# Rope rounded one tile later, attention without counting events, and the causal mask of the maximum pass added by a matmul

### What is the reference?

```python
x = x + s * g                        # end of block 0
xn = _layernorm(x)
q = (xn @ Wq.T)  # 32 heads of 16;   k, v = xn @ Wk.T, xn @ Wv.T   # 8 heads of 16
q = q * cos + _rotate_half(q) * sin  # the same for k (rope)
scores = einsum('bhgtd,bhkd->bhgtk', qg, k) / sqrt(16)
scores = where(causal, scores, finfo.min)
ctx = einsum('bhgtk,bhkd->bhgtd', softmax(scores), v)
s = ctx @ Wo.T
w_gu, w_d = dequantised 4-bit weights          # 512 x 2752 and 1376 x 512
g = silu(einsum(silu(xn @ w_gate) * (xn @ w_up), w_d))
return x + s * g
```

### What was edited?

Five places. (1) ScalarE's rounding of a rope tile and VectorE's subtraction for it come one tile later; the dequantised pieces 4 and 5 of the first step are made one or two tiles earlier, one of them in other banks. (2) The scales of FFN step 1 are fetched before the last stores of q and k are waited for, and TensorE waits for them inside the second product, no longer ahead of the first. (3) The semaphores that only counted (`item_seen`, `diag_seen`) go. (4) An item with the diagonal gets a second matmul in the same bank, of a float32r identity with a 128 x 128 float32r mask, on its last 128 columns. (5) VectorE then takes the maximum of every item with the plain reduction.

```diff
-        MADE = {(1, 2): 0, (2, 0): 1, (2, 2): 2, (3, 0): 3, (3, 2): 4, (3, 4): 5}
-        ROWS = {(1, 2): 0, (2, 1): 1, (2, 3): 2, (3, 1): 3, (3, 3): 4, (3, 5): 5}
+        MADE = {(1, 2): 0, (2, 0): 1, (2, 2): 2, (3, 0): 3, (3, 1): 4, (3, 3): 5}
+        ROWS = {(1, 2): 0, (2, 1): 1, (2, 3): 2, (3, 1): 3, (3, 2): 4, (3, 4): 5}
...
             def scales(s):
-                if s > 0:
-                    sp.wait_ge(w_ready, 6 * s + 1)
+                if s > 1:
+                    sp.wait_ge(w_ready, 6 * (s - 1) + 1)
...
+            scales(1)
             for r in range(CHUNKS * ROT - HALVES + 1, CHUNKS * ROT):
                 stored(r)
             for s in range(LAST):
-                scales(s + 1)
+                if s > 0:
+                    scales(s + 1)
...
                     act.activation(qf[:, m % 2], bank[:, 2 + m % 2], ACT.Copy).then_inc(qf_ready, 1)
-                    if m >= 1:
-                        round_rope(c, m - 1)
+                    if m >= 1 and c * ROT + m >= 2:
+                        round_rope(c * ROT + m - 2)
...
                     dve.tensor_tensor(qc[:, r % 2], bank[:, 4 + r % 2], qc[:, r % 2], ALU.add).then_inc(rope_ready, 1)
-                    dve.wait_ge(qh_ready, r + 1)
-                    dve.tensor_tensor(ql[:, r % HALVES], qc[:, r % 2], qh[:, r % HALVES].bitcast(F32), ALU.subtract).then_inc(ql_ready, 1)
+                    if r > 0:
+                        low_rope(r - 1)
...
-                if at + w == (q + 1) * P:
-                    dve.sem_inc(item_seen, 1)
-                    dve.tensor_tensor_reduce(sc, sc, mask[:, CH - w:CH], 1.0, LEAST, ALU.add, ALU.max,
-                                             mx[:, u, h % 2, h // 2, q:q + 1]).then_inc(spare_free, 1)
-                else:
-                    dve.tensor_reduce(mx_first[:, h % 2, h // 2, q:q + 1], sc, AX.X, ALU.max).then_inc(spare_free, 1)
+                into = mx[:, u] if at + w == (q + 1) * P else mx_first[:, :, :, :]
+                dve.tensor_reduce(into[:, h % 2, h // 2, q:q + 1], sc, AX.X, ALU.max).then_inc(spare_free, 1)
...
             def body(s, b):
-                pe.wait_ge(sz_in, 32 * (s + 2))
                 gate_up(s, b, 0, 0)
 
                 def first_piece():
                     pe.wait_ge(h_ready, tile(s, b, 0, 0) + 3)
+                    pe.wait_ge(sz_in, 32 * (s + 2))
                     piece(s + 1, b, *PIECES[0])
...
-                pe.matmul(spare_bank(number)[:, 0:w], qst[u][0:M_ROW, h // 2, q * P:q * P + P],
-                          kst[u][0:M_ROW, h % 2, at:at + w], start=True, stop=True).then_inc(spare_ps, 1)
+                last = at + w == (q + 1) * P
+                mm = pe.matmul(spare_bank(number)[:, 0:w], qst[u][0:M_ROW, h // 2, q * P:q * P + P],
+                               kst[u][0:M_ROW, h % 2, at:at + w], start=True, stop=not last)
+                if last:
+                    mm = pe.matmul(spare_bank(number)[:, w - P:w], ident_r[:, :], mask_r[:, :], start=False, stop=True)
+                mm.then_inc(spare_ps, 1)
```

More of the change, by code:

```diff
@@ L828 @@
 LOADED = 8 * 16
-LEAST = -3.0e38
 SPARE = 3
@@ L925, in layer1 @@
         hh, hl = place("hh", [P, 2, CH], F32R, 193), place("hl", [P, 2, CH], F32R, 197)
-        ident, mask = place("ident", [P, P], F32, 203.5), place("mask", [P, CH], F32, 204)
+        ident, mask = place("ident", [P, P], F32, 203.5), place("mask", [P, P], F32, 204)
+        mask_r, ident_r = place("mask_r", [P, P], F32R, 204.5), place("ident_r", [P, P], F32R, 205)
         mt = place("mt", [HG * QB, STACKS, P], F32R, 206)
@@ L963, in layer1 @@
         const_in, cleared = sem("const_in"), sem("cleared")
-        item_seen, diag_seen = sem("item_seen"), sem("diag_seen")
         qk_in = [sem(f"qk_in{u}") for u in range(STACKS)]
@@ L989, in rope, with row_banks @@
             return c * ROT + k
-        def row_banks(s, n):
-            return (6, 7) if s == 0 else (2 * (n % 2), 2 * (n % 2) + 1)
+        def row_banks(s, b, n):
+            if s == 0:
+                return (0, 1) if (b, n) == (1, 1) else (6, 7)
+            return 2 * (n % 2), 2 * (n % 2) + 1
         def piece_number(s, b, n):
@@ L1246, in _ @@
                         pool.wait_ge(exp_done, n * NC + c + 1)
-                        pool.sem_inc(diag_seen, 1)
                         p = prob[:, c // 2 % 2, c % 2 * 2:c % 2 * 2 + 2, span(h, k):span(h, k) + P]
@@ L1267, in _ @@
             act.dma_start(ident[:, :], ident_d).then_inc(const_in, 16)
-            act.dma_start(mask[:, :], mask_d).then_inc(const_in, 16)
+            act.dma_start(mask[:, :], mask_d[:, CH - P:]).then_inc(const_in, 16)
             act.dma_start(fixed[:, :, :], fixed_d).then_inc(const_in, 16)
@@ L1307, in _, with round_rope @@
             high_parts(0, range(TPC))
-            def round_rope(c, k):
-                r = rope(c, k)
+            def round_rope(r):
                 act.wait_ge(rope_ready, r + 3)
@@ L1331, in _ @@
                             high_parts(c + 1, (m - 2, m - 1))
+            round_rope(CHUNKS * ROT - 1)
             act.wait_ge(q_free, CHUNKS * ROT)
@@ L1428, in piece @@
                     src, into = qw[:, 0], [flat(a[s % 2][:, k])[0:rows] for a in (wdh, wdl)]
-                scale_bank, zero_bank = (v3(bank[:, k]) for k in row_banks(s, n))
+                scale_bank, zero_bank = (v3(bank[:, k]) for k in row_banks(s, b, n))
                 dve.tensor_scalar(v3(wq[:, :]), v3(src), lane_shift[0:rows, 0:1], 15, ALU.logical_shift_right,
@@ L1526, in low_parts, with low_rope @@
                                       xth[:, :, at:at + P].bitcast(F32), ALU.subtract).then_inc(xtl_ready, 1)
+            def low_rope(r):
+                dve.wait_ge(qh_ready, r + 1)
+                dve.tensor_tensor(ql[:, r % HALVES], qc[:, r % 2], qh[:, r % HALVES].bitcast(F32), ALU.subtract).then_inc(ql_ready, 1)
             def values(c):
@@ L1571, in _ @@
                             pick(0, 1)
+            low_rope(CHUNKS * ROT - 1)
             values(CHUNKS - 1)
@@ L1635, in _ @@
             dve.wait_ge(const_in, 48)
+            dve.tensor_copy(mask_r[:, :], mask[:, :])
+            dve.tensor_copy(ident_r[:, :], ident[:, :])
             clear(0)
@@ L1690, in piece @@
                 number = piece_number(s, b, n)
-                scale_bank, zero_bank = (bank[:, k] for k in row_banks(s, n))
+                scale_bank, zero_bank = (bank[:, k] for k in row_banks(s, b, n))
                 pe.wait_ge(hot_ready, number + 1)
-                pe.wait_ge(w_ready, number + (1 if n == 0 or s == 0 else 0))
+                pe.wait_ge(w_ready, number + (1 if n == 0 or s == 0 and number < 4 else 0))
+                if s == 0 and number == 4:
+                    pe.wait_ge(v_ready, CHUNKS)
                 if kind == "gu":
```

### What does the profiler show before the change?

The page is one execution under the profiler, slowest core; times in us unless marked ns, Lnnn a source line. Parts: engine busy times, 40 slices in busy tenths (PEclk is TensorE's granted clock), DMA queues, the critical chain, the costliest instruction groups (busy, mean ns, idle before and its releaser), DMA issues.

```text
span 1491.6 us, 20742 instructions
## 1 busy us (share of the span) xinstructions
PE 1350.5 (91%) x6642; PEld 928.8 (62%) x6642; DVE 1063.0 (71%) x2495; ACT 619.0 (41%) x859; POOL 334.7 (22%) x387
## 2 busy tenths in 40 slices
PE   3788998982988699999999997999999999999998
PEld 2566776761766577777777764555555555555467
DVE  6887977774777455555554576888888888888547
ACT  4643755442432111111111110566666666666662
POOL 2653567441322000000000000222212222212221
PEclk9978998985999899999999995999999999999999
DMA  6111200005333100000100050111112132221002
GB/s 217 54 36 49 85 0 29 0 29 182 109 120 110 61 21 22 22 24 20 36 8 16 5 96 1 33 33 33 33 38 58 36 90 61 62 62 33 2 29 85
DMA packets 45171, 76.15 MB, mean 51 GB/s; under 512 B 9556, under 2 KB 16804, under 8 KB 45076
## 3 DMA queue, kind: packets, MB, share of 16 engines
q1 hardware_dynamic: 43086, 73.36, 17.8%
q10 hardware_dynamic: 1990, 1.62, 0.4%
HBM read 55.67 MB, written 19.01 MB: 50 GB/s over the span
## 4 chain that ended last, share of the span: by engine, by line
PE 61%; DVE 6%; issue 3%; ACT 2%; DVEq 1%; ACTq 1%; DMA 0%; POOL 0%; POOLq 0%; SPq 0%
PE d_bank L1827 12%; PE d_bank L37 10%; PE d_bank L1867 9%; PE d_bank L39 9%; PE d_bank L38 9%; PE d_bank L1851 9%; DVE d_bank L1586 1%; PE d_bank L1875 1%; DVE mx_first L1589 1%; DVEq L1592 1%; PE d_bank L1696 1%; DVE hl L1449 0%; DVE hs L1446 0%; DVE ql L1558 0%; ACT hh L1348 0%
## 5 line engine op out<-in xcount | busy, mean ns | idle before, releaser
L1384 ACT ACTIVATE prob<-d_bank 128x1024 f32<-128x1024 f32 (+3 forms) x384 | 303.2, 811 | 220.5 <-PE d_bank L1851 216.4
L1586 DVE CUSTOM_DVE_ANT_0 d_bank<-d_bank,mask 128x128 f32<-128x128 f32 (+3 forms) x512 | 247.4, 503 | 61.1 <-PE d_bank L1827 54.9
L1827 PE MATMUL d_bank<-kst,qst 96*128 96x512 f32 (+3 forms) x768 | 268.5, 390 | 6.2 <-DVE mx_first L1589 3.1
L1827 PEld LDWEIGHTS d_bank<-kst,qst 96*128 96x128 f32 x768 | 145.5, 193 | 154.0 <-DVE mx L1586 56.4
L1851 PE MATMUL d_bank<-qst,kst 98*128 98x512 f32 (+3 forms) x768 | 210.5, 357 | 0.5 <-ACT prob L1384 0.5
L1249 POOL TENSOR_SCALAR_AFFINE_SELECT prob<-prob 128x256 f32<-128x256 f32 x256 | 104.4, 408 | 458.3 <-ACT prob L1384 456.8
L1589 DVE TENSOR_REDUCE mx_first<-d_bank 128x1 f32<-128x512 f32 x256 | 176.2, 688 | 17.8 <-PE d_bank L1827 13.1
L1867 PE MATMUL d_bank<-prob,vst 128*32 128x512 f32 (+3 forms) x1536 | 164.5, 500 | 1.2 <-POOL prob L1249 1.2
L1340 ACT ACTIVATE hs<-d_bank 128x512 f32<-128x512 f32 (+1 forms) x44 | 26.3, 598 | 311.7 <-PE d_bank L39 311.7
L37 PE MATMUL d_bank<-xtl,wgh 128*128 (+1 forms) x352 | 141.2, 401 | 11.2 <-DMA zz<-z_gu_scr 11.2
L1851 PEld LDWEIGHTS d_bank<-qst,kst 98*128 98x128 f32 x768 | 129.7, 191 | 18.7 <-ACT prob L1384 8.2
(11 more groups left out here) (256 smaller groups left out, 2429.2 us busy)
## 6 DMA issues: line engine op xcount, KB each, us to landing
wst<-L_ffn_w SPq DMA_DIRECT2D x8, 1024.0 KB, 6.6
qst<-q_scr SPq DMA_DIRECT2D x32, 256.0 KB, 4.6
qw<-L_ffn_qweight_gu SPq DMA_DIRECT2D x40, 128.0 KB, 2.6
xb<-L_attn_x SPq DMA_DIRECT2D x4, 1024.0 KB, 6.7
x_d<-xb SPq DMA_DIRECT2D x4, 1024.0 KB, 4.3
xb<-x_d SPq DMA_DIRECT2D x4, 1024.0 KB, 6.4
q_scr<-qh SPq DMA_DIRECT2D x16, 256.0 KB
q_scr<-ql SPq DMA_DIRECT2D x16, 256.0 KB
```

The lines of the kernel that those rows point to most:

```text
L1384: act.activation(prob[:, c // 2 % 2, c % 2 * 2:c % 2 * 2 + 2, lo:], score_bank[c % 2][:, :, lo:], ACT.Exp, scale=D ** -0.5).then_inc(exp_d ...
L1586: dve.tensor_tensor_reduce(sc, sc, mask[:, CH - w:CH], 1.0, LEAST, ALU.add, ALU.max, mx[:, u, h % 2, h // 2, q:q + 1]).then_inc(spare_free, 1)
L1827: pe.matmul(spare_bank(number)[:, 0:w], qst[u][0:M_ROW, h // 2, q * P:q * P + P], kst[u][0:M_ROW, h % 2, at:at + w], start=True, stop=True ...
```

### How fast was the old version?

| | before |
|---|---|
| time, median of 3 | 1494.02 us |
| profiled execution, its own time | 1493.29 us |
| its span | 1491.6 us |
| TensorE (PE) busy | 1350.5 us, 91%, 6642 matmuls |
| VectorE (DVE) busy | 1063.0 us, 71%, 2495 instructions |
| ScalarE (ACT) busy | 619.0 us, 41% |
| GpSimd (POOL) busy | 334.7 us, 22% |
| share of PE in the chain that ended last | 61% |

### What was expected?

The prediction took TensorE to set the pace in attention, with some slack, and its start to bound the FFN. From 1494 us, 13 us off ahead of and at the FFN plus 26 us in attention gave 1507 us, range 1482 to 1530.

### Did it help?

Slower: a run takes 1.3% more time than it did.

The changed kernel took 1511.43 us (median of 4, 1510.06 to 1516.47) where the kernel before took 1493.92 (median of 4). The ratio is 1.0127, 95% interval 1.0097 to 1.0156: slower by 19 us (14 to 23).

The account below looks back on a forecast made before the run.

Parts of the forecast that it names:

- earlier scales and later rounding of rope: Ahead of the FFN and in the rope stage: both moves together take 13 us off.
- The stop at the start of the FFN: TensorE waits there for the last store of k, then two scale fetches; fetching ahead of the stores starts it 5.7 us earlier.
- Rope's later rounding: Rope stage: VectorE waits 0.7 us for ScalarE at each of 20 tiles, 14 us; hiding it, perhaps half on the path.
- The counting events: In attention: the counting events lie off the path, so removing them adds nothing to the sum.
- A short matmul: TensorE in attention: 128 columns with own weights take 0.115 us, 3.7 us a group, 59 us in all without slack.
- About half of the added 59 us: Attention: bubbles and VectorE's bank hand-back 0.14 us earlier hide half the added matmuls; 1.6 us a group, 26 us, show.
- 3.4 us of bubbles a group: TensorE in attention: 31.6 us a group less an estimated 28.2 us of work, mostly short waits for a bank or exp.
- The way to the other side: Attention: if VectorE's hold on spare banks sets the pace, attention stays 31.6 us a group, 1481 us; faster by over 0.5%: 0.2.

### Why was the prediction right in its total and wrong in two of its steps?

Forecast were 1507 us, range 1482 to 1530, with a chance of 0.6 for slower by over 0.5%. Measured were 1511.4 us, slower by 1.27% (0.97 to 1.56). The main cause is the mask's matmul: without its 512 instances the changed kernel took 1466.6 us, with them 1511.4, 45 us more, or 0.088 us each, on an engine that has hardly any room in attention. The clock of TensorE is no rival: the mean granted clock was 0.952 in the profiled execution before and 0.953 in the one after.

By ratios of the kernels timed, all against 1493.9 us, the 19 us fall into four parts. Each part is a difference of ratios and uncertain by 4 to 6 us:

| part | forecast | measured |
|---|---|---|
| earlier scales and later rounding of rope | -13 | -14 (the change without the mask's move is 0.9844 of before, the kernel before without its counting events 0.9935; the rest is this part) |
| no counting events | 0 | -10 (-13 to -6) |
| plain reduction in place of the masked one | in the next term | -3 (-5 with the mask matmul in place) |
| 512 matmuls of identity and mask | +26, with the row above | +45 |
| sum | +13 | +19 |

- *The stop at the start of the FFN hangs on two late fetches of scales, 5.7 us.* Right in kind, a little too large: with the fetches alone moved, the stop fell by 4.3 us, from 11.2 to 6.9, and the kernel from 1493.9 to 1487.7 us; TensorE then waits for VectorE's last copy of the values, 1 us behind the weights that the prediction took as the end.
- *Rope's later rounding takes away a wait of 0.7 us at each tile, of which half shows, 7 us.* The direction and the cause are borne out: VectorE waited for the rounding 20 times and 13.9 us in all before, 3 times and 3.4 us after, and the last projection matmul came 98.4 us behind the first in the changed kernel, where two kernels with the old rounding took 104.3. Of these 6 us some 2 are given back, for the FFN starts 13.3 us behind the last projection matmul, and 11.0 us behind it with only the fetches moved. In the changed kernel VectorE waits 4.2 us for the last piece's weights, now wanted earlier, and 2.0 us for the last rounding, whose buffer SyncE hands back late. The 11.2 us stop of TensorE is there in full. The net 4 us seen in these single executions lie below the 7 of the forecast and below the 8 that remain of the ratios when fetches and events are taken off; the ratios are too uncertain to decide between them.
- *The counting events lie off the path, 0 us.* Wrong. Taking them out alone made the kernel before faster by 0.65%, about 10 us. VectorE began a masked reduction 0.57 us after the matmul's start with the event and 0.43 us without. An event is not counted as busy, so the rows showed it as nothing; it delays the hand-back of a bank by 0.14 us when VectorE is waiting for that item. How the 10 us divide between the events on VectorE and those on GpSimd is open.
- *A short matmul takes 0.115 us of TensorE.* Right: a 256 wide item grew from 0.46 to 0.57 us from start to start, and with the mask matmul done twice each second one cost 0.108 us over the whole kernel by the ratios (1.0496 against 1.0127).
- *About half of the added 59 us disappears in bubbles (short stretches in which TensorE waits) and in VectorE's relief, 26 us show.* Mis-sized. The bubbles swallowed about a quarter: 45 of 59 us showed. VectorE's shorter instruction gave back 3 to 5 us by the ratios, not clear of noise, and 8 to 10 in attention of single executions. The move of the mask as a whole, the changed kernel against the same kernel with the old mask, cost 42 us (37 to 48) in place of 26. The estimate of 3.4 us of bubbles a group may stand, but most of them were no room for this work. The likely reason is that the new matmul sits between an item's scores and its reduction and moves the reduction back: VectorE's waits for TensorE ahead of these reductions were 46.4 us without the mask matmul, 72.4 with it and 119.4 with it done twice. That this order is what kept the bubbles from filling was not tried by itself.
- *The way to the other side, VectorE's hold on the banks sets the pace, 1481 us.* Refuted. With no mask matmul in either, the kernel took 1472.0 us with the masked reduction and 1466.6 with the plain one.

So the total came within 5 us of the measured time by luck: two misses of opposite sign nearly cancelled, 10 us of events not seen, and some 16 us of matmuls taken as hidden. The Trainium skill, page "TensorE: Matmul & The Clock Gate", section "Back-to-back issue gap", gives 81 ns a matmul of 128 columns in a steady stream of loads and matmuls. For 512 that is an estimated 41 us. The 0.088 us measured over the whole kernel lies near it, the 0.11 us between single items and of a second mask matmul above it; the measurements decide here.

Without the mask's move the rest of the change is a gain: 1472.0 us, 1.6% below the kernel before.

### What carries over to other kernels?

Before work moves from VectorE to TensorE, ask which of them still has room in that stage. A matmul of 128 columns with weights of its own cost 0.09 to 0.11 us here on a TensorE that was nearly full, and what it took off VectorE, an instruction tail of 0.14 us, was worth 0.01 to 0.02 us. Bubbles of an in-order pipeline are not free room: of 59 us of added matmuls they took in 14. It is safer to count them as room only for work that does not lie in the chain that makes them, though that rule is argued from the waits here and not tried. And an event that a waiting engine must issue ahead of its real instruction is latency on the path (0.14 us here), though no busy time shows it: compare the distance from the releasing instruction to the start, with and without.

### What was not expected of the hardware?

- A semaphore event between the wait and the instruction cost 0.14 us on VectorE (0.57 to 0.43 us from the matmul's start) and 0.10 us on GpSimd (0.98 to 0.88), where the engine was waiting. 512 events on VectorE and 256 on GpSimd came to 10 us of the whole (6 to 13).
- A mask matmul behind a matmul of 256 columns was followed after 0.06 us, a second one behind it after 0.11. With one mask matmul the other 0.05 us showed behind it, in the next pair of matmuls (0.121 to 0.171 us at 256 columns). Its own distance to the next matmul thus understates what it costs.
